# Scaling the last group's softmax rows tile by tile instead of all at once

## The chip, the cores and the metric

The kernel runs on all 8 cores of one Trainium2 chip, as one program with different data. The time is the device time of the slowest core in microseconds (us); a profile of one execution lists what each engine did and when. The engines are called PE (TensorE, matrix products; PEld is its weight load), DVE (VectorE), ACT (ScalarE), POOL (GpSimd) and SP (SyncE, which issues most transfers).

## The reference, cut to what matters

```python
x = L0_attn_hidden_states                       # (2, 512, 512), float32
x = x + 0.5 * ffn(layernorm(x))                 # gated FFN, width 1792
x = x + attn(layernorm(x), w_qkv, w_o)          # 32 heads, 8 key/value heads, head width 128
x = x + 0.5 * ffn(layernorm(x))                 # the same weights again

# inside attn, for each key/value head h and its 4 query heads g
scores = einsum('bqhgd,bkhd->bhgqk', q, k) * 128 ** -0.5
bias   = where(rel >= 0, -slope * sqrt(rel), -inf)   # rel = query position - key position
attn   = softmax(scores + bias)
out    = einsum('bhgqk,bkhd->bqhgd', attn, v)
return out @ w_o
```

## The kernel before, in words

Each core owns 128 of the 512 tokens of one batch element: of every block of 128 tokens its share of 32. The first FFN and the keys and values are computed for all 512 tokens of the batch element on each core; queries, attention output and the second FFN only for the core's own 128. Every float32 product is made of three products of rounded parts: each operand is split into a high part (a rounded copy, made by ACT) and a low part (the difference, made by DVE or POOL), so nearly everything on PE's input side passes through a cast on ACT and a subtraction on DVE or POOL.

Attention runs in `NG` = 8 groups, one for each key/value head with its four query heads. A group has four score tiles t = 0 to 3: 128 rows (4 heads x 32 own tokens of token block t) by 128(t+1) keys, as the mask is causal, so tile 3 is 128x512 and tile 0 is 128x128. The steps of a group, with the names used below:

- PE `score` (L869 to L871, L1009) writes a tile; DVE `bias_max` (L714) adds the bias and takes the row maximum; ACT `exp` (L505) makes the exponentials and, in a second small instruction, reads out the row sum into `row_sum`.
- DVE `scale_probs` (L721, L725) takes the reciprocals of the row sums and multiplies each tile, from tile 3 down to tile 0, in place (SBUF to SBUF).
- PE `turn_probs(g, n)` (L1024) transposes the scaled tiles into PSUM in three blocks n = 0, 1, 2 (4, 3 and 3 transposes). Block 0 needs all four tiles and takes them in the order 3, 2, 1, 0. ACT `pt_high` (L513, L514) makes the high part of each block, DVE `pt_low` (L730) the low part.
- PE `weigh_values` (L1039 to L1048) multiplies with the values, ACT `o_high` (L519) and DVE `o_low` (L736) split the result, and PE `project_out` (L1057 to L1061) multiplies with the output weights.

The order on each engine is written out by hand in a loop of rounds (`for i in ROUNDS`); each engine runs its own list strictly in order, and semaphores counted in the program tie the lists together. Round i does the scores of group i+1 and the transposes and value products of group i. Round 6 (`NG - 2`) prepares the last group, 7, round 7 finishes it. In round 6 DVE's list is: `bias_max` of tiles 3 and 2 of group 7, the low part of the values, `pt_low(6, 0)`, `pt_low(6, 1)`, `bias_max` of tiles 1 and 0, `pt_low(6, 2)`, `scale_probs(7)`, `o_low(6)`. ACT's list has `pt_high` of group 6 among the four exponentials of group 7, then the cast of the second output weight panel of group 6 (L442), then `o_high(6)`. PE's list ends the round with `weigh_values(6)` and begins the next with `turn_probs(7, 0)` and `turn_probs(7, 1)`, then one head of `project_out(6)`, `turn_probs(7, 2)`, a second head, `weigh_values(7)`, the remaining heads and `project_out(7)`.

Weights come in panels of 512 KB over SP's queue into a ring of five raw buffers; a panel's high part is cast by ACT (L442), its low part made by POOL (`low`, L374, 128x1024 elements SBUF to SBUF) or for some panels by DVE (L665). SP issues the next load into a raw buffer when the low part of the panel in it is done. After the last group come the row statistics (DVE, L623), and the second FFN.

The semaphores the change touches: `exp_done` counts exponentials (4 for each group), `inv_done` reciprocals (one for each group so far), `probs_ready` scaled tiles, which PE waits for tile by tile.

Of the kernel before, what the change touches and what calls it, by code (L numbers as in the profile page):

```python
# [19 lines left out]
QT = SEQ // P  # L20
# [6 lines left out]
NG, GH = 8, 4  # L27
# [26 lines left out]
def round_panels(i):  # L54

    g = i + 3
    early = [("o", i, 0)] if i == NG - 2 else []
    queries = [("q", g, 0), ("q", g, 1)] if g < NG else [("o", NG - 1, 0), ("o", NG - 1, 1)] if g == NG else []
    if i == NG - 2:
        queries = [("o", i, 1)]  # L60
    outs = [("o", i, 0), ("o", i, 1)] if 0 < i < NG - 2 else []
    keys = [("k", g // 2)] if g % 2 == 0 and g < NG else []
    values = [("v", g // 2)] if g % 2 == 0 and g < NG else []
    if i == NG - 1:
        values = [("gu2", 2, 0), ("gu2", 2, 1), ("d2", 2)]
    return early, queries, outs, keys, values
# [40 lines left out]
def macaron_program(nc, x_in, w_gu, w_d, ln_w, w_k, w_v, w_q, w_o, ident_in, dist_in, out):  # L107
    ctx = ExitStack()
    with ctx:
        def sem(name):  # L110
            return ctx.enter_context(nc.semaphore(name))
# [6 lines left out]
        def place(name, shape, dt, at=None):  # L118

            size = 4  # L120
            for n in shape[1:]:
                size *= n
            where = cursor[0] if at is None else at
            if at is None:
                cursor[0] += (size + 31) // 32 * 32
                assert cursor[0] <= base + arena_bytes, (name, cursor[0] - base, arena_bytes)
            return nc.alloc_sbuf_tensor_at(name, shape, dt, offset=where)
# [11 lines left out]
        row_sum = place("row_sum", [P, 2, QT], F32)  # L139
        row_inv = place("row_inv", [P, 2, QT], F32)  # L140
# [99 lines left out]
        def parts_to(idx):  # L240
# [18 lines left out]
        s_done, biased, exp_done, inv_done, probs_ready = (  # L259
            sem(n) for n in ("s_done", "biased", "exp_done", "inv_done", "probs_ready"))  # L260
# [359 lines left out]
        def _(dve):  # L620
# [38 lines left out]
            def low(panel):  # L659
                if panel not in LOW_ON_DVE:  # L660
                    return
                w = NUMBER[panel]
                hi, lo = panel_parts(panel)
                dve.wait_ge(high_done, w)
                dve.tensor_tensor(lo, raw[w % RING][:, :], f(hi), ALU.subtract).then_inc(low_dve_done, 1)  # L665
# [20 lines left out]
            def k_low(g):  # L686
                dve.wait_ge(k_hi_done, g + 1)
                dve.scalar_tensor_tensor(k_lo[:, :], pj_bank[JOB["k", g] % 2][:, :], -2.0 ** g, f(k_hi[:, :]), ALU.mult,
                                         ALU.subtract).then_inc(k_lo_done, 1)

            def q_low(g):
                dve.wait_ge(q_hi_done, g + 1)
                src = pj_bank[JOB["qt", g] % 2][:, :].rearrange("p (h t r) -> p t h r", h=GH, t=QT)
                view = lambda ap: ap.rearrange("p t (h r) -> p t h r", h=GH)
                dve.tensor_tensor(view(q_lo[:, :, :]), src[:, 1:, :, :], view(f(q_hi[:, :, :])),
                                  ALU.subtract).then_inc(q_lo_done, 1)

            def v_low(n):
                m, late = divmod(n, 2)
                dve.wait_ge(v_hi_done, n + 1)  # L700
                src = pj_bank[JOB["v", n] % 2]
                if late:
                    dve.tensor_tensor(v_lo[m % 2][:, 2, :], src[:, 0:2 * P], f(v_hi[m % 2][:, 2, :]),
                                      ALU.subtract).then_inc(v_lo_done, 1)
                else:
                    dve.tensor_tensor(v_lo[m % 2][:, 0:2, :], src[:, :], f(v_hi[m % 2][:, 0:2, :]),
                                      ALU.subtract).then_inc(v_lo_done, 1)

            def bias_max(g, t):

                u = QT * g + QT - 1 - t
                w = (t + 1) * P
                dve.wait_ge(s_done, u + 1)
                dve.tensor_tensor_reduce(scores[g % 2][:, SCORE_AT[t]:SCORE_AT[t + 1]], s_bank[u % 2][:, 0:w],  # L714
                                         dist[:, SEQ - w:SEQ], SCALE * 2.0 ** -g, 3e38, ALU.add, ALU.min,
                                         neg_max[:, g % 2, t:t + 1]).then_inc(biased, 1)

            def scale_probs(g):

                dve.wait_ge(exp_done, QT * (g + 1))  # L720
                dve.reciprocal(row_inv[:, g % 2, :], row_sum[:, g % 2, :]).then_inc(inv_done, 1)  # L721
                dve.wait_ge(inv_done, g + 1)
                for t in reversed(range(QT)):
                    s = scores[g % 2][:, SCORE_AT[t]:SCORE_AT[t + 1]]
                    dve.tensor_scalar(s, s, row_inv[:, g % 2, t:t + 1], None, ALU.mult).then_inc(probs_ready, 1)  # L725

            def pt_low(g, n):
                dve.wait_ge(pt_hi_done, 3 * g + n + 1)
                part = slice(PT_AT[n], PT_AT[n + 1])
                dve.tensor_tensor(pt_lo[g % 2][:, part], pt_bank[(3 * g + n) % 2][:, 0:PT_AT[n + 1] - PT_AT[n]],  # L730
                                  f(pt_hi[g % 2][:, part]), ALU.subtract).then_inc(pt_lo_done, 1)

            def o_low(g):
                src = o_bank[:, :].rearrange("p (t h r) -> p h t r", t=QT, h=GH)
                dve.wait_ge(o_hi_done, g + 1)
                dve.tensor_tensor(o_lo[g % 2][:, :, :, :], src, f(o_hi[g % 2][:, :, :, :]),  # L736
                                  ALU.subtract).then_inc(o_lo_done, 1)
# [60 lines left out]
            for i in ROUNDS[1:]:  # L798
                if i < NG - 1:
                    bias_max(i + 1, 3)  # L800
                    bias_max(i + 1, 2)
                if i + 1 < NG:

                    v_low(i + 1)
                if i >= 0:
                    pt_low(i, 0)
                    pt_low(i, 1)
                if i < NG - 1:
                    bias_max(i + 1, 1)
                    bias_max(i + 1, 0)  # L810
                if i >= 0:
                    pt_low(i, 2)
                if i == -1:
                    q_low(i + 2)
                if i < NG - 1:
                    scale_probs(i + 1)
                if i >= 0:
                    o_low(i)
                if 0 <= i < NG - 2:
                    q_low(i + 2)  # L820
                if i + 2 < NG:
                    k_low(i + 2)
                for panels in round_panels(i):
                    for panel in panels:
                        if panel != ("d2", 2):
                            low(panel)
# [40 lines left out]
        def _(pe):  # L867
# [27 lines left out]
            def rows_ready(signal, idx, k):  # L895

                starts = [ks.start for _, ks in turn_parts(idx)]
                if k in starts:
                    pe.wait_ge(signal, parts_to(idx - 1) + starts.index(k) + 1)
# [387 lines left out]
```

## Time and profile before

| | |
|---|---|
| device time, median of the runs | 306.09 us (lowest 305.77) |
| profiled execution: span of the slowest core (core 4) | 303.4 us (cores: 300.6 to 303.4) |
| between that span and the median | 2.7 us |
| busy in the span: PE, ACT, POOL, DVE | 293.3, 161.9, 154.6, 142.7 us |
| DMA | 42.01 MB, mean 138 GB/s |

The page gives the profiled execution's own time as its span, from the first to the last instruction; what lies around it is in the runs' times alone. Times in the rows are counted from the span's start on the slowest core. A busy time says how long instructions of an engine were under way; what an engine waits for is read from a row's bracket, which gives the idle time before an instruction and the instruction that ended it.

### The profile page before, as it was taken

The page shows a single profiled execution, that of the slowest core. Times are in us where ns is not written, and L with a number is a line of the kernel's source. Part 1 is how long each engine was busy: PE and PEld are TensorE (multiplying, and loading weights), DVE is VectorE, ACT ScalarE, POOL GpSimd, SP SyncE. Part 2 cuts the span into 40 slices and gives each one's busy share as a digit, 9 for nine tenths or more (in the row PEclk, how much of TensorE's full clock was granted, in tenths as well). Part 3 has the DMA queues.
Part 4 walks back from the last instruction along what each step waited for, and adds up shares of the span by engine and source line. Part 5 has one row for each costly group of instructions (what it writes and reads, how often), then busy time and mean ns, then how long its engine had stood idle before and what let it go on. Part 6 is the DMA issues. An engine that isn't in the chain of part 4 may idle for free.

```text
span 303.4 us, 4071 instructions; the slowest of 8 cores (300.6 to 303.4 us)
## 1 busy us (share of the span) xinstructions
PE 293.3 (97%) x1540; PEld 250.5 (83%) x1540; DVE 142.7 (47%) x273; ACT 161.9 (53%) x306; POOL 154.6 (51%) x85
## 2 busy tenths in 40 slices
PE   6699999999999999999999999999999997999996
PEld 6599888888888888878888898888989896877875
DVE  1836301111111112683455665366645457478783
ACT  1545413233545442245695767757775666648551
POOL 0735906366585853236098096807953465217500
PEclk9699999999999999999999999999999999999999
DMA  6964523314363654002145348351737063254920
GB/s 164 298 240 138 177 102 91 117 55 112 119 202 140 189 158 138 3 0 78 62 129 174 114 123 267 104 202 64 241 120 258 12 214 134 69 159 167 264 104 35
DMA packets 12259, 42.01 MB, mean 138 GB/s; under 512 B 1360, under 2 KB 1744, under 8 KB 12240
## 3 DMA queue, kind: packets, MB, share of 16 engines
q1 hardware_dynamic: 11952, 41.42, 43.3%
q10 hardware_dynamic: 288, 0.33, 0.5%
q8 instruction: 12, 0.20, 0.2%
q14 instruction: 7, 0.06, 0.1%
HBM read 41.48 MB, written 0.26 MB: 138 GB/s over the span
## 4 chain that ended last, share of the span: by engine, by line
PE 86%; DMA 4%; DVE 4%; ACT 3%; POOL 2%; issue 1%; ACTq 0%; POOLq 0%
PE bank L869 22%; PE bank L871 22%; PE bank L870 22%; PE bank L1024 3%; DMA x_own<-x_dram 2%; DMA raw<-w_d_dram 2%; PE bank L1057 2%; PE bank L1061 2%; PE bank L1058 2%; PE bank L877 1%; PE bank L983 1%; PE bank L892 1%; PE bank L1039 1%; PE bank L878 1%; PE bank L881 1%; PE bank L1047 1%
## 5 line engine op out<-in xcount | busy, mean ns | idle before, releaser
L374 POOL TENSOR_TENSOR gu_lo<-raw,gu_hi 128x1024 fp32r<-128x1024 f32 x17 | 42.3, 2487 | 54.1 <-ACT gu_hi L442 54.1
L374 POOL TENSOR_TENSOR wq_lo<-raw,wq_hi 128x1024 fp32r<-128x1024 f32 x16 | 38.4, 2420 | 37.3 <-ACT wq_hi L442 37.3
L869 PE MATMUL bank<-n_hi,gu_hi 128*128 128x512 f32 (+1 forms) x116 | 43.2, 373 | 0.0
L870 PE MATMUL bank<-n_lo,gu_hi 128*128 128x512 f32 (+1 forms) x116 | 43.1, 371 | 0.0
L871 PE MATMUL bank<-n_hi,gu_lo 128*128 128x512 f32 (+1 forms) x116 | 43.0, 371 | 0.0
L672 DVE TENSOR_TENSOR hf<-bank,silu 128x512 f32<-128x512 f32 x14 | 9.7, 691 | 66.6 <-ACT silu L468 66.6
L468 ACT ACTIVATE silu<-bank 128x512 f32<-128x512 f32 x14 | 8.4, 598 | 48.7 <-PE bank L871 48.7
L869 PE MATMUL bank<-d_hi,h_hi 128*128 128x512 f32 (+1 forms) x72 | 28.3, 393 | 0.0
L871 PE MATMUL bank<-d_hi,h_lo 128*128 128x512 f32 (+1 forms) x72 | 27.6, 384 | 0.0
L870 PE MATMUL bank<-d_lo,h_hi 128*128 128x512 f32 (+1 forms) x72 | 27.6, 383 | 0.0
L869 PEld LDWEIGHTS bank<-n_hi,gu_hi 128*128 128x128 f32 x116 | 22.0, 190 | 3.7
L870 PEld LDWEIGHTS bank<-n_lo,gu_hi 128*128 128x128 f32 x116 | 22.0, 190 | 3.7
L871 PEld LDWEIGHTS bank<-n_hi,gu_lo 128*128 128x128 f32 x116 | 21.9, 189 | 3.8
L442 ACT CAST gu_hi<-raw 128x1024 fp32r<-128x1024 f32 x23 | 23.8, 1049 | 1.2 <-DMA raw<-w_gu_dram 1.0
L505 ACT ACTIVATE scores<-scores,neg_max 128x512 f32<-128x512 f32 (+3 forms) x32 | 17.8, 559 | 6.4 <-DVE neg_max L714 6.3
L730 DVE TENSOR_TENSOR pt_lo<-bank,pt_hi 128x512 fp32r<-128x512 f32 (+2 forms) x24 | 13.3, 556 | 14.8 <-ACT pt_hi L514 14.6
L714 DVE CUSTOM_DVE_ANT_0 scores<-bank,dist 128x512 f32<-128x512 f32 (+3 forms) x32 | 14.4, 486 | 12.4 <-PE bank L871 12.4
L725 DVE TENSOR_SCALAR scores<-scores,row_inv 128x512 f32<-128x512 f32 (+3 forms) x32 | 18.3, 636 | 0.3
L869 PE MATMUL bank<-wv_hi,n_hi 128*128 128x256 f32 x64 | 18.1, 284 | 0.0
L870 PE MATMUL bank<-wv_lo,n_hi 128*128 128x256 f32 x64 | 18.1, 283 | 0.0
L871 PE MATMUL bank<-wv_hi,n_lo 128*128 128x256 f32 x64 | 18.1, 283 | 0.0
L374 POOL TENSOR_TENSOR wo_lo<-raw,wo_hi 128x1024 fp32r<-128x1024 f32 x7 | 16.9, 2411 | 0.0
(178 smaller groups left out, 747.9 us busy)
## 6 DMA issues: line engine op xcount, KB each, us to landing
raw<-w_gu_dram SPq DMA_DIRECT2D x24, 512.0 KB, 4.2
raw<-w_q_dram SPq DMA_DIRECT2D x16, 512.0 KB, 4.5
raw<-w_o_dram SPq DMA_DIRECT2D x16, 512.0 KB, 4.7
raw<-w_d_dram SPq DMA_DIRECT2D x12, 512.0 KB, 5.3
raw<-w_k_dram SPq DMA_DIRECT2D x4, 512.0 KB, 4.4
raw<-w_v_dram SPq DMA_DIRECT2D x4, 512.0 KB, 4.0
x_others<-x_dram SPq DMA_DIRECT2D x2, 256.0 KB, 8.4
x_others<-x_dram ACTq DMA_DIRECT2D x1, 256.0 KB, 6.2
```

The costliest lines, as they stand in the source:

```text
L374: pool.tensor_tensor(lo, raw[w % RING][:, :], f(hi), ALU.subtract).then_inc(low_pool_done, 1)
L442: act.copy(panel_parts(panel)[0], raw[w % RING][:, :]).then_inc(high_done, 1)
L468: act.activation(silu[c % 2][:, :], ffn_g[c % 2][:, :], ACT.Silu).then_inc(silu_done, 1)
L505: act.activation(s, s, ACT.Exp, bias=neg_max[:, g % 2, t:t + 1], scale=-1.0, accum_out=row_sum[:, g % 2, t:t + 1]).then_inc(exp_done, 1)
L672: dve.tensor_tensor(hf[c % 2][:, :], ffn_u[c % 2][:, :], silu[c % 2][:, :], ALU.mult).then_inc(h_done, 1)
L714: dve.tensor_tensor_reduce(scores[g % 2][:, SCORE_AT[t]:SCORE_AT[t + 1]], s_bank[u % 2][:, 0:w], dist[:, SEQ - w:SEQ], SCALE * 2.0 ** -g, ...
L725: dve.tensor_scalar(s, s, row_inv[:, g % 2, t:t + 1], None, ALU.mult).then_inc(probs_ready, 1)
L730: dve.tensor_tensor(pt_lo[g % 2][:, part], pt_bank[(3 * g + n) % 2][:, 0:PT_AT[n + 1] - PT_AT[n]], f(pt_hi[g % 2][:, part]), ALU.subtract) ...
L869: pe.matmul(dst, w_hi, m_hi, start=first, stop=False)
L870: pe.matmul(dst, w_hi, m_lo, start=False, stop=False)
L871: return pe.matmul(dst, w_lo, m_hi, start=False, stop=last)
L1024: ins = pe.transpose(dst[:, at * P:(at + 1) * P], scores[g % 2][:, SCORE_AT[t] + j * P:SCORE_AT[t] + (j + 1) * P], ident[:, :])
```

## The change

The scaling of group 7 alone is cut in three. Tile 3 is scaled between `pt_low(6, 0)` and `pt_low(6, 1)`, tile 2 behind `bias_max` of tiles 1 and 0 and ahead of `pt_low(6, 2)`, tiles 1 and 0 where all four were scaled before. Each part waits for the exponentials it needs (29, 30 and 32 instead of 32 for all), takes the reciprocals of its own row sums, and waits for its own reciprocal. The other groups keep one step.

```diff
-            def scale_probs(g):
-
-                dve.wait_ge(exp_done, QT * (g + 1))
-                dve.reciprocal(row_inv[:, g % 2, :], row_sum[:, g % 2, :]).then_inc(inv_done, 1)
-                dve.wait_ge(inv_done, g + 1)
-                for t in reversed(range(QT)):
+            def scale_probs(g, low=0, high=QT, order=1):
+
+                dve.wait_ge(exp_done, QT * g + QT - low)
+                tiles = slice(low, high)
+                dve.reciprocal(row_inv[:, g % 2, tiles], row_sum[:, g % 2, tiles]).then_inc(inv_done, 1)
+                dve.wait_ge(inv_done, g + order)
+                for t in reversed(range(low, high)):
                     s = scores[g % 2][:, SCORE_AT[t]:SCORE_AT[t + 1]]
                     dve.tensor_scalar(s, s, row_inv[:, g % 2, t:t + 1], None, ALU.mult).then_inc(probs_ready, 1)
...
                     pt_low(i, 0)
+                    if i == NG - 2:
+                        scale_probs(NG - 1, QT - 1, QT, 1)
                     pt_low(i, 1)
                 if i < NG - 1:
                     bias_max(i + 1, 1)
                     bias_max(i + 1, 0)
+                if i == NG - 2:
+                    scale_probs(NG - 1, QT - 2, QT - 1, 2)
                 if i >= 0:
                     pt_low(i, 2)
                 if i == -1:
                     q_low(i + 2)
-                if i < NG - 1:
+                if i < NG - 2:
                     scale_probs(i + 1)
+                elif i == NG - 2:
+                    scale_probs(NG - 1, 0, QT - 2, 3)
                 if i >= 0:
                     o_low(i)
```

## Rows read from the trace of the kernel before

**Rows 1.** The page's part 4: the chain of waits, shares of the span by engine.

```profile
PE 86%; DMA 4%; DVE 4%; ACT 3%; POOL 2%; issue 1%; ACTq 0%; POOLq 0%
```

**Rows 2.** Busy us of each engine in a stretch, with instructions, clock, DMA share, GB/s.

```profile
255.00:257.40 2.40, 0.62 (x5) 0.33 (x4) 2.40 (x2) 0.59 (x1) 2.18 (x1) 1.00 0.00 0
...
280.00:303.40 23.40, 20.66 (x100) 16.60 (x98) 15.64 (x21) 10.45 (x16) 5.45 (x2) 1.00 0.45 140
```

**Rows 3.** Timeline of PE, 254 to 260: start, duration, line, operation, idle before.

```profile
254.61 0.36 PE L1047 MATMUL bank<-pt_lo,v_hi 128*128 128x256 f32 x1
...
255.05 0.49 PE L1024 MATMUL bank<-ident,scores 128*128 128x128 f32 x3
255.27 0.27 PE L1024 MATMUL bank<-ident,scores 128*128 128x128 f32 x1
257.32 0.66 PE L1024 MATMUL bank<-ident,scores 128*128 128x128 f32 x4 [1.78 <-DVE scores L725]
...
259.05 0.55 PE L1024 MATMUL bank<-ident,scores 128*128 128x128 f32 x3
```

**Rows 4.** Timeline of DVE, 250 to 259, in small windows so that each scaling stands alone.

```profile
250.06 0.69 DVE L730 TENSOR_TENSOR pt_lo<-bank,pt_hi 128x512 fp32r<-128x512 f32 x1
...
251.73 0.56 DVE L730 TENSOR_TENSOR pt_lo<-bank,pt_hi 128x384 fp32r<-128x384 f32 x1 [0.98 <-ACT pt_hi L514]
...
252.76 0.42 DVE L730 TENSOR_TENSOR pt_lo<-bank,pt_hi 128x256 fp32r<-128x256 f32 x1
253.69 0.18 DVE L721 RECIPROCAL row_inv<-row_sum 128x4 f32<-128x4 f32 x1 [0.51 <-ACT scores L505]
253.90 0.49 DVE L725 TENSOR_SCALAR scores<-scores,row_inv 128x512 f32<-128x512 f32 x1
254.30 0.41 DVE L725 TENSOR_SCALAR scores<-scores,row_inv 128x384 f32<-128x384 f32 x1
254.63 0.35 DVE L725 TENSOR_SCALAR scores<-scores,row_inv 128x256 f32<-128x256 f32 x1
254.89 2.37 DVE L725 TENSOR_SCALAR scores<-scores,row_inv 128x128 f32<-128x128 f32 x1
...
258.30 0.69 DVE L730 TENSOR_TENSOR pt_lo<-bank,pt_hi 128x512 fp32r<-128x512 f32 x1 [0.44 <-ACT pt_hi L514]
258.91 0.55 DVE L730 TENSOR_TENSOR pt_lo<-bank,pt_hi 128x384 fp32r<-128x384 f32 x1
```

**Rows 5.** Timeline of POOL, 246 to 262.

```profile
249.46 2.41 POOL L374 TENSOR_TENSOR wo_lo_over_n<-raw,wo_hi_over_n 128x1024 fp32r<-128x1024 f32 x1 [2.83 <-ACT wo_hi_over_n L442]
254.68 2.51 POOL L374 TENSOR_TENSOR wo_lo_over_n<-raw,wo_hi_over_n 128x1024 fp32r<-128x1024 f32 x1 [2.81 <-ACT wo_hi_over_n L442]
```

**Rows 6.** Timelines of POOL and of DVE around the scaling of group 1.

```profile
158.49 2.38 POOL L374 TENSOR_TENSOR wv_lo<-raw,wv_hi 128x1024 fp32r<-128x1024 f32 x1
...
158.86 0.18 DVE L721 RECIPROCAL row_inv<-row_sum 128x4 f32<-128x4 f32 x1 [0.51 <-ACT scores L505]
159.07 2.09 DVE L725 TENSOR_SCALAR scores<-scores,row_inv 128x512 f32<-128x512 f32 x1
161.08 0.41 DVE L725 TENSOR_SCALAR scores<-scores,row_inv 128x384 f32<-128x384 f32 x1
```

**Rows 7.** Timeline of ACT, 250 to 259: row sums, output cast, casts of transposed blocks.

```profile
250.55 0.19 ACT L505 ACTIVATION_READ_ACCUMULATOR scores<-scores,neg_max 128x1 f32 x1
...
253.47 0.19 ACT L505 ACTIVATION_READ_ACCUMULATOR scores<-scores,neg_max 128x1 f32 x1
...
255.25 0.59 ACT L519 CAST o_hi<-bank 128x512 fp32r<-128x512 f32 x1 [0.65 <-PE bank L1048]
257.69 0.97 ACT L514 CAST pt_hi<-bank 128x512 fp32r<-128x512 f32 x2 [1.85 <-PE bank L1024]
```

**Rows 8.** The chain that ended last, in order of time, 257 to 304: start, duration, what.

```profile
267.24 0.62 DVE stat L623
...
283.08 5.59 DMA raw<-w_d_dram
```

## The prediction

> **What bounds the kernel now.** I read the page's part 4 first: in the chain of waits TensorE (PE) holds 86% [rows 1], so almost anything that does not hold up PE is free. What one change to the softmax of the last group can be worth must therefore be read from the places where PE stands still. Next comes the table by stages [rows 2]: in 255.00 to 257.40 us PE is busy 0.62 of 2.40 us, at a granted clock of 1.00 (the full level, 2.4 GHz). PE's own timeline names the cause [rows 3]: three transposes of the last group's probabilities start from 255.05 to 255.27, the fourth (tile 0) only at 257.32, after 1.78 us of idleness released by VectorE's scaling at L725. The seven other cores have the same line with 1.77 or 1.78 us, so the slowest core is no exception.
>
> VectorE's timeline shows that this is not an amount of work [rows 4]: the reciprocal starts at 253.69 and the first scaling takes 0.49 us, yet all four last until 257.26. Tile 0, the narrowest (128x128), takes 2.37 us where tile 2 (128x384) takes 0.41. The reason stands on another engine: GpSimd (POOL) begins a split of an output weight panel (L374) at 254.68 and ends at 257.19 [rows 5]. Tile 0's scaling, issued at 254.89, comes after that start and ends when POOL does; tile 1's, issued at 254.63, came before. Group 1 shows it for another tile: scaling issued at 159.07 under a POOL split of 158.49 to 160.87 takes 2.09 us instead of 0.49, and the next VectorE instruction starts at 161.08, 0.21 us after POOL's end; the reciprocal at 158.86, in the same split, takes its usual 0.18 [rows 6]. So a scaling that finds POOL at work waits for its end; a reciprocal or a PSUM subtraction does not (the one at 250.06 keeps 0.69 us inside the split of 249.46 to 251.87 [rows 4, 5]).
>
> **The change, part by part.** Nothing moves on SP's, POOL's or ScalarE's (ACT) queue and no transfer is added. On VectorE, one reciprocal becomes three (0.21 us from its start to the scaling behind it [rows 4]) and the four scalings go to three places. I follow VectorE in its new order.
>
> Tile 3. Its exponential's sum is read out until 250.74 [rows 7], after the subtraction of 250.06; VectorE wakes 0.03 us after the sum in the old order (253.66 to 253.69), so reciprocal at 250.77, scaling at 250.98. POOL's split lasts to 251.87, so the scaling waits; with group 1's 0.21 the next instruction starts at 252.08. This is the price of the change: the subtraction for the second transposed block, 251.73 before, is 0.35 us late. The two bounds are 0 (no wait: scaling over by 251.47, before 251.73) and 0.54 (a full 0.40 after POOL's end, at 252.27); I take 0.35, since rows 6 show this very tile under a split.
>
> The Trainium skill, SBUF — State Buffer, section "SBUF: two separate sides", says that VectorE in a two-port mode and GpSimd take one port pair exclusively, the first to start holding it for its whole instruction. Read strictly that is 0.54 where the row gives 0.35, an argument against moving tile 3 under POOL's split; both leave the sum as it is, but by the stricter one the third subtraction below has 0.35 of cover left, not 0.54.
>
> Queued behind tile 3: that subtraction and the two bias steps (1.03 together, 251.73 to 252.76 [rows 4]) now last from 252.08 to 253.11. ACT's last two exponentials, which wait for those steps, move by the same 0.35: the last sum is out at 254.01 instead of 253.66. ACT's cast of the weight panel follows in order, and POOL's split behind it, which began 1.02 us after the last sum (253.66 to 254.68), goes from 255.03 to 257.54 [rows 5, 7].
>
> Tile 2. Reciprocal at 253.11, scaling at 253.32, 0.33 us (254.30 to 254.63 [rows 4]): 253.65; POOL is idle. The third subtraction moves from 252.76 to 253.65 and ends at 254.07 with its 0.42. PE multiplies by its result at 254.61 [rows 3]: covered by 0.54 us. Without that cover each late tenth would be a tenth of PE. (The second subtraction, 252.08 plus its 0.56, is over by 252.64 and has more.)
>
> Tiles 1 and 0. The sum is out at 254.01, VectorE free at 254.07: reciprocal 254.07, scalings at 254.28 and 254.54 (0.26 apart, 254.63 to 254.89 [rows 4]), the last over by about 254.9. POOL starts at 255.03: this time the scalings win, by 0.49 us from issue to issue. In the old order tile 0 lost by 0.21 (254.89 against 254.68), because all four stood behind the last exponential.
>
> PE. It still arrives at 255.05, as the split of the values' work is unchanged. The third transpose starts at 255.27, 0.22 after the first, so the fourth follows at 255.38 instead of 257.32: 1.94 us earlier. What is late next? ACT's cast of group 6's output runs 255.25 to 255.84; the cast of the first transposed block is due 0.37 after the fourth transpose (257.32 to 257.69 [rows 3, 7]), at 255.75, and starts at the latest at 255.84. On VectorE the subtraction of that output, hidden before behind tile 0, now waits for ACT's 255.84 and runs 255.87 to 256.48 (0.61 to the next start, 258.30 to 258.91 [rows 4]). The subtraction of the first transposed block starts 0.61 after that block's cast (257.69 to 258.30), at 256.45 at the latest, so it finds VectorE busy until 256.48: 0.12 later than 258.30 moved by 1.94. PE waits for it before the transposes of 259.05 (0.75 behind 258.30 [rows 3, 4]): now 257.23. **1.82 us** are left. POOL's second panel, 0.35 later at 257.54, is asked for by the third and fourth head of group 6's output, behind the transposes of 257.23, one head's product and the whole value product: covered. SP's load into the raw buffer that this panel frees also goes out 0.35 later; it is a panel of the last FFN, which starts behind the statistics of 267.24 [rows 8]: covered.
>
> After that every link (output cast, two weight casts, VectorE's split, the statistics, the last FFN) is started by the one before it [rows 8], so I let the 1.82 through. The sum is against the profiled execution: span 303.4, so 301.58; 2.7 us lie between that span and the median of the runs, 306.09. I keep them: 306.09 - 1.82 = 304.27, **304.3 us**. A measurement of this kernel tells about 2% from no change, 6.1 us; this gain, 0.6%, is far under it.
>
> **Rivals.** A, the forecast, 304.3; its own range is 303.7 to 304.9: the two lowest times shown lie 0.32 apart, the gain may be 1.94, and the 0.35 may reach PE.
>
> B, slower: tile 0 loses to POOL again. It decides if VectorE's chain is over 0.49 us later than summed. Tile 0 then waits to 257.54 instead of 257.19, so PE gets 0.35 us less than now: 306.4. For it: three more stops on VectorE's queue, one of them under POOL. Against: POOL's start is tied to the last exponential (1.02 us after its sum), tile 0 is now issued 0.53 after it.
>
> C, the gain is lost in the last FFN. For: from 280.00 PE is busy 20.66 of 23.40 us, and a weight load of 5.59 us stands in the chain [rows 2, 8]. Against: the DMA engines are busy 0.45 of that stage, and the load is released by a POOL split, that by an ACT cast, and those move too. Lost wholly: 306.1; by half: 305.2.
>
> D, the change does not do what it says: tile 0's scaling is long for another reason than POOL, and stays so. It would be released no earlier, and the 0.35 comes on top: 306.4. Against: rows 6.
>
> **How the numbers follow.** A 0.74; C 0.13, half of it under 305.6; B 0.07; D 0.03; something that no row shows 0.03, of which 0.01 faster and 0.02 slower by over 2%. The range 303.4 to 305.6 holds A with 0.3 us for a lower base and the half-lost C: about 0.8. All named cases lie within 2%: faster 0.01, same 0.97, slower 0.02.
>
> **What would show it.** PE's fourth transpose at L1024 straight behind the third, without the 1.78 us; tile 3's scaling 1.1 us long under POOL's split, the three others 0.3 to 0.4 us; POOL's second split 0.35 us later; the transposes of 259.05 1.8 us earlier; the same 1.8 at the statistics (267.24) and at the end. Tile 0 at over 2 us means B or D, the 1.8 at the statistics but not at the end means C. The prediction is wrong if the time is not under 305.6, or if the gain comes from anywhere but that gap.

## The result and the profile after

The changed kernel takes 302.77 us (median of 4 runs, 302.55 to 303.02), the kernel before 305.93 in that comparison; the ratio is 0.9918, with a 95% interval of 0.9890 to 0.9946. Two later comparisons of the same pair, over more runs, gave 0.9935 (0.9909 to 0.9960) and 0.9936 (0.9913 to 0.9959). One execution of the kernel before took 334.75 us: the medians of 306.09 and 305.93 count it, the ratios leave out executions in which a die was disturbed, so 0.9918 is not the quotient of the two medians. The forecast was 304.3 us, 1.82 us under a base of 306.09 (a ratio of 0.9941), with a range of 303.4 to 305.6. So the direction held, and so did the size of the gain: 0.9941 lies inside all three intervals. The time itself lies 0.6 us below the range; why is told below.

The profile after is of a slowest core with another number, 3 instead of 4, and its clock of rows is shifted: PE's first score product of group 7 starts at 246.12 us here and at 247.58 us in the trace before. What comes ahead of it is unchanged code. I use that product as the zero of the last stretch; adding 1.46 us to a time of the following rows makes it comparable with [rows 3 to 8]. The stretch ends where VectorE starts the row statistics. Both ends in the trace before (PE, then VectorE):

```profile
247.58 0.40 PE L869 MATMUL bank<-k_hi,q_hi 128*128 128x512 f32 x1
...
267.16 0.69 DVE L623 BATCH_NORM_STATS2 stat<-bank 128x6 f32<-128x512 f32 x1
```

PE's timeline after (columns as in [rows 3]):

```profile
246.12 0.40 PE L876 MATMUL bank<-k_hi,q_hi 128*128 128x512 f32 x1
...
253.15 0.36 PE L1054 MATMUL bank<-pt_lo,v_hi 128*128 128x256 f32 x1
253.35 0.40 PE L1055 MATMUL bank<-pt_hi,v_lo 128*128 128x512 f32 x1
253.59 0.93 PE L1031 MATMUL bank<-ident,scores 128*128 128x128 f32 x7
...
255.75 0.55 PE L1031 MATMUL bank<-ident,scores 128*128 128x128 f32 x3
```

The three and four transposes of [rows 3] have become one run of seven: the bracket with 1.78 us of idleness is gone. In the 2.40 us that answer to the gap of [rows 2] PE is now busy 2.30 instead of 0.62:

```profile
253.54:255.94 2.40, 2.30 (x15) 1.71 (x14) 1.53 (x3) 1.46 (x3) 2.38 (x1) 1.00 0.02 7
```

VectorE's and POOL's timelines after, against [rows 4, 5]:

```profile
249.31 0.16 DVE L722 RECIPROCAL row_inv<-row_sum 128x1 f32<-128x1 f32 x1
249.50 1.19 DVE L726 TENSOR_SCALAR scores<-scores,row_inv 128x512 f32<-128x512 f32 x1
250.62 0.54 DVE L731 TENSOR_TENSOR pt_lo<-bank,pt_hi 128x384 fp32r<-128x384 f32 x1
...
251.64 0.15 DVE L722 RECIPROCAL row_inv<-row_sum 128x1 f32<-128x1 f32 x1
251.82 0.42 DVE L726 TENSOR_SCALAR scores<-scores,row_inv 128x384 f32<-128x384 f32 x1
252.15 0.42 DVE L731 TENSOR_TENSOR pt_lo<-bank,pt_hi 128x256 fp32r<-128x256 f32 x1
252.55 0.17 DVE L722 RECIPROCAL row_inv<-row_sum 128x2 f32<-128x2 f32 x1
252.75 0.35 DVE L726 TENSOR_SCALAR scores<-scores,row_inv 128x256 f32<-128x256 f32 x1
253.02 0.28 DVE L726 TENSOR_SCALAR scores<-scores,row_inv 128x128 f32<-128x128 f32 x1
254.41 0.69 DVE L737 TENSOR_TENSOR o_lo<-bank,o_hi 128x512 fp32r<-128x512 f32 x1 [1.11 <-ACT o_hi L519]
255.02 1.15 DVE L731 TENSOR_TENSOR pt_lo<-bank,pt_hi 128x512 fp32r<-128x512 f32 x2
...
248.00 2.42 POOL L374 TENSOR_TENSOR wo_lo_over_n<-raw,wo_hi_over_n 128x1024 fp32r<-128x1024 f32 x1 [2.98 <-ACT wo_hi_over_n L442]
253.53 2.38 POOL L374 TENSOR_TENSOR wo_lo_over_n<-raw,wo_hi_over_n 128x1024 fp32r<-128x1024 f32 x1 [3.12 <-ACT wo_hi_over_n L442]
...
263.85 0.68 DVE L623 BATCH_NORM_STATS2 stat<-bank 128x6 f32<-128x512 f32 x1
```

Tile 0 is issued at 253.02, 0.51 us ahead of POOL's second split, and takes 0.28 us instead of 2.37. Tile 3 pays for it with 1.19 us under the first split (248.00 to 250.42). From the first score product to the statistics the last row gives 263.85 - 246.12 = 17.73 us; before it was 19.57 to 19.58 on seven cores and 19.56 on one, after it is 17.73 or 17.74 on all eight: **1.84 us**.

### The profile page after: what moved, and what is told of

Read it like the earlier page. It is cut to its first block, busy times and chain, and to the rows that moved or that the text cites. A ratio compares the mean times of both kernels' runs of the same rounds, so it can differ in the third digit from the quotient of the medians.

```text
span 300.8 us, 4073 instructions; the slowest of 8 cores (298.2 to 300.8 us)
## 1 busy us (share of the span) xinstructions
PE 292.6 (97%) x1540; PEld 250.0 (83%) x1540; DVE 139.5 (46%) x275; ACT 161.5 (54%) x306; POOL 154.8 (51%) x85
## 4 chain that ended last, share of the span: by engine, by line
PE 88%; DMA 4%; DVE 3%; ACT 2%; POOL 2%; issue 1%; ACTq 0%; POOLq 0%
PE bank L876 23%; PE bank L878 22%; PE bank L877 22%; PE bank L1031 3%; DMA raw<-w_d_dram 2%; PE bank L1064 2%; PE bank L1068 2%; PE bank L1065 2%; DMA x_own<-x_dram 2%; PE bank L1046 1%; PE bank L1054 1%; PE bank L884 1%; PE bank L990 1%; PE bank L899 1%; PE bank L885 1%; PE bank L888 1%
## 5 line engine op out<-in xcount | busy, mean ns | idle before, releaser
L442 ACT CAST wq_hi<-raw 128x1024 fp32r<-128x1024 f32 x16 | 16.2, 1067 | 0.0
```

The lines of the kernel that those rows point to most:

```text
L442: act.copy(panel_parts(panel)[0], raw[w % RING][:, :]).then_inc(high_done, 1)
```

## The experiments

Theory L says that the change removed one wait, tile 0's wait for POOL. Rival W says that the scaling taken out from behind the last exponential is what counts; rival S, that the larger gain of the first comparison comes from something more. All kernels but one start from the changed kernel.

**again: the changed kernel once more.**

> The changed kernel, unaltered. Its profile shows the statistics 17.73 us after the first score product of group 7 on every core, against 19.57 before: 1.84 us. Theory L (the lock: only tile 0's wait behind POOL's split was removed): the ratio to the kernel before settles near 1 - 1.84/305.9 = 0.994, and a larger gain in a single comparison (302.77 against 305.93, 3.2 us) is spread from the start of the program, which the change does not touch. Rival S (the change gives something more that the stretch from group 7 to the statistics does not hold): the ratio stays near 0.990, and a stretch other than that one is shorter on every core.

Measured: ratio 0.9935 (0.9909 to 0.9960); 17.72 to 17.74 us on every core. The mean over the eight cores' spans and the runs that the ratio counts is 299.86 us against 301.71 of the kernel before in that comparison: 1.85 us less. S falls: averaged over the cores, the whole program is shorter by what the last stretch lost. The slowest of eight cores scatters more, and the larger part of the scatter arises at the start. Here is the stretch from 8 to 20 us of the two profiled slowest cores, core 4 before and core 3 after (busy times as in [rows 2], then the granted clock):

```profile
8.00:20.00 12.00, 9.74 (x60) 9.37 (x61) 8.45 (x17) 5.74 (x9) 7.31 (x10) 0.72 0.99 316
```

```profile
8.00:20.00 12.00, 10.21 (x71) 9.84 (x71) 8.55 (x16) 6.51 (x11) 6.70 (x9) 0.86 0.98 315
```

In unchanged code the one did 60 products at a granted clock of 0.72, the other 71 at 0.86. Their first score products of group 7 are already 1.46 us apart. From the statistics to the end of the span the cores differ again, by 0.9 us in the trace before (36.24 to 37.10) and by 1.6 us in this run's (35.90 to 37.48).

**cast_late: one step as before, POOL's split later.** The only experiment on the kernel before.

```diff
                 if i >= 0:
                     pt_high(i, 0)
+                if i == NG - 1:
+                    high(("o", NG - 2, 1))
...
-                if i:
+                if i and i != NG - 2:
                     for panel in queries:
                         high(panel)
```

> The kernel before with its one-step scaling; only ACT's cast of the second output panel of group 6 is moved from behind the last exponential to behind the first transposed block of group 7, so that POOL's split starts at about 257 us in the old clock of the rows instead of 254.7. Theory L: tile 0's scaling takes about 0.3 us instead of 2.37, the 1.78 us gap of PE ahead of the fourth transpose is gone, and the statistics come about 17.8 us after the first score product of group 7 (19.57 before, 17.73 with the three steps); time about 304.1. Rival W (the work: the gap closes only when the scaling of tiles 3 and 2 is taken out from behind the last exponential): the gap and 19.57 stay; time about 305.9.

Measured: ratio 0.9899 (0.9849 to 0.9950, 6 runs). The four scalings now last 1.27 us together, and POOL comes after them (VectorE, POOL and PE of this kernel; first score product at 247.56):

```profile
253.66 0.18 DVE L723 RECIPROCAL row_inv<-row_sum 128x4 f32<-128x4 f32 x1 [0.51 <-ACT scores L505]
253.88 1.27 DVE L727 TENSOR_SCALAR scores<-scores,row_inv 128x512 f32<-128x512 f32 x4
...
257.32 2.39 POOL L374 TENSOR_TENSOR wo_lo_over_n<-raw,wo_hi_over_n 128x1024 fp32r<-128x1024 f32 x1 [5.48 <-ACT wo_hi_over_n L442]
...
255.03 0.93 PE L1026 MATMUL bank<-ident,scores 128*128 128x128 f32 x7
```

The statistics start at 265.29, 17.73 us after the first product: the changed kernel's figure to the hundredth, with all of the scaling behind the last exponential. W falls. The cast on ACT moved here together with POOL's split; the next experiment leaves ACT's order alone. The Trainium skill, SBUF — State Buffer, section "Who interferes with whom", says that of VectorE in a two-port mode and GpSimd whoever issues first has the shared ports for the whole instruction; this trace agrees on that order, as the same scaling of tile 0 took 2.37 us behind POOL's start and fits into 1.27 us with three others ahead of it.

**third_late: the third step behind POOL's start.** The step of tiles 1 and 0 comes after the subtraction of group 6's output.

```diff
-                elif i == NG - 2:
-                    scale_probs(NG - 1, 0, QT - 2, 3)
                 if i >= 0:
                     o_low(i)
+                if i == NG - 2:
+                    scale_probs(NG - 1, 0, QT - 2, 3)
```

> The changed kernel with its third step (tiles 1 and 0) moved behind the subtraction of group 6's output, so that it is asked for at about 256.5 us in the clock of the rows, under POOL's second split (255.0 to 257.5). Theory L: tile 1's scaling takes about 1 us and ends with POOL, PE's fourth transpose starts near 257.9, later than before the change, and the statistics come about 20.1 us after the first score product; time about 306.4. Rival W: both scalings take about 0.3 us each, the fourth transpose starts near 257.2 and the statistics come at about 19.4; time about 305.7.

Measured: ratio 1.0042 (1.0014 to 1.0070), 306.77 us: slower than the kernel before. The slowest core, 7 (first score product at 246.51; VectorE, POOL, PE):

```profile
255.60 0.82 DVE L726 TENSOR_SCALAR scores<-scores,row_inv 128x256 f32<-128x256 f32 x1
256.35 0.28 DVE L726 TENSOR_SCALAR scores<-scores,row_inv 128x128 f32<-128x128 f32 x1
...
253.93 2.35 POOL L374 TENSOR_TENSOR wo_lo_over_n<-raw,wo_hi_over_n 128x1024 fp32r<-128x1024 f32 x1 [3.13 <-ACT wo_hi_over_n L442]
...
253.99 0.38 PE L1031 MATMUL bank<-ident,scores 128*128 128x128 f32 x2
256.48 0.85 PE L1031 MATMUL bank<-ident,scores 128*128 128x128 f32 x5 [2.11 <-DVE scores L726]
```

Tile 1 ends 0.14 us after POOL's split, as L has it, and PE is idle 2.11 us, now ahead of the third transpose, tile 1's. The fourth transpose stands 10.15 to 10.23 us after the first product on the eight cores (9.74 before, 7.80 in the changed kernel). The statistics, expected at 20.1, come at 19.98 and 19.99 on two cores, but at 21.38 to 21.44 on six. The stages show why (256.40 to 259.00, columns as in [rows 2]; first core 3, one of the two, then core 1, one of the six):

```profile
256.40:259.00 2.60, 2.60 (x17) 2.34 (x16) 0.47 (x2) 0.54 (x2) 0.00 (x0) 1.00 0.08 32
...
256.40:259.00 2.60, 2.60 (x9) 2.13 (x9) 0.71 (x2) 0.54 (x2) 0.00 (x0) 0.50 0.14 57
```

Behind the gap core 1 runs at the lower level of the granted clock, 1.2 GHz, and does nine products where core 3 does seventeen. On all six this stretch or the next shows 0.50 to 0.70, on the other two both show 1.00. That costs about 1.4 us on top of the gap. Behind the 1.78 us gap of the kernel before, the granted clock stayed at 1.00 on all eight cores; core 4:

```profile
257.40:262.30 4.90, 4.90 (x28) 4.11 (x29) 2.04 (x4) 1.68 (x5) 0.00 (x0) 1.00 0.33 107
```

**two_steps: a smaller margin, one tile more behind the last exponential.**

```diff
-                if i == NG - 2:
-                    scale_probs(NG - 1, QT - 2, QT - 1, 2)
...
-                    scale_probs(NG - 1, 0, QT - 2, 3)
+                    scale_probs(NG - 1, 0, QT - 1, 2)
```

> The changed kernel with two steps: tile 3 alone early, tiles 2, 1 and 0 behind the last exponential. By the rows tile 0 is then issued 0.83 us after the last exponential's sum and POOL's split starts 1.02 us after it, a margin of 0.19 us instead of 0.49. Theory L: any margin above nothing is as good as a large one, so the statistics come at 17.7 to 17.8 us as with three steps, time as the changed kernel. Rival W: the gain is in proportion to the scaling taken out, so with one tile left behind more the fourth transpose and the statistics are about 0.3 us later. If the margin is not there, tile 0 waits to the end of POOL's split, and the statistics come at about 19.9.

Measured: ratio 0.9940 (0.9912 to 0.9969). VectorE and POOL (first score product at 247.12):

```profile
253.75 0.88 DVE L726 TENSOR_SCALAR scores<-scores,row_inv 128x384 f32<-128x384 f32 x3
...
254.35 0.28 DVE L726 TENSOR_SCALAR scores<-scores,row_inv 128x128 f32<-128x128 f32 x1
...
254.53 2.38 POOL L374 TENSOR_TENSOR wo_lo_over_n<-raw,wo_hi_over_n 128x1024 fp32r<-128x1024 f32 x1 [3.13 <-ACT wo_hi_over_n L442]
```

Tile 0 wins by 0.18 us, and the statistics come at 17.72 or 17.73 us on every core, not 0.3 later. This margin is as good as the 0.51 us of the changed kernel.

**split_all: three steps in every group but the first.**

```diff
-                    if i == NG - 2:
-                        scale_probs(NG - 1, QT - 1, QT, 1)
+                    if i < NG - 1:
+                        scale_probs(i + 1, QT - 1, QT, 2 * i + 1)
...
-                if i == NG - 2:
-                    scale_probs(NG - 1, QT - 2, QT - 1, 2)
+                if 0 <= i < NG - 1:
+                    scale_probs(i + 1, QT - 2, QT - 1, 2 * i + 2)
...
-                if i < NG - 2:
-                    scale_probs(i + 1)
-                elif i == NG - 2:
-                    scale_probs(NG - 1, 0, QT - 2, 3)
+                if i == -1:
+                    scale_probs(0)
+                elif i < NG - 1:
+                    scale_probs(i + 1, 0, QT - 2, 2 * i + 3)
```

> The changed kernel with the three steps in groups 1 to 7 instead of group 7 alone. Theory L: in the other groups PE has projections to do between the value product and the next transposes, so a scaling that waits for POOL ends nothing there: from the first score product of group 0 to that of group 7 it stays at 106.06 us (106.03 to 106.10 in every trace so far), the statistics stay 17.73 us after the latter, time as the changed kernel. Rival W: each of the six other groups gives back part of what it scales late, up to 1.8 us each where tile 0 waits, so the 106.06 shrinks by more than 1 us.

Both theories missed: ratio 1.0041 (1.0014 to 1.0069), some 3 us slower than the changed kernel. From the first score product of group 0 to that of group 7 it is not 106.06 us but 108.10 or 108.11 on three cores and 109.69 to 109.75 on five. The timelines of core 0 in round 0 (VectorE, POOL, PE):

```profile
154.04 2.67 DVE L726 TENSOR_SCALAR scores<-scores,row_inv 128x512 f32<-128x512 f32 x1
156.63 0.55 DVE L731 TENSOR_TENSOR pt_lo<-bank,pt_hi 128x384 fp32r<-128x384 f32 x1
...
157.84 1.31 DVE L726 TENSOR_SCALAR scores<-scores,row_inv 128x384 f32<-128x384 f32 x1
159.07 0.41 DVE L731 TENSOR_TENSOR pt_lo<-bank,pt_hi 128x256 fp32r<-128x256 f32 x1
...
154.03 2.40 POOL L374 TENSOR_TENSOR wk_lo<-raw,wk_hi 128x1024 fp32r<-128x1024 f32 x1
156.39 2.55 POOL L374 TENSOR_TENSOR wv_lo<-raw,wv_hi 128x1024 fp32r<-128x1024 f32 x1
...
157.23 0.45 PE L1054 MATMUL bank<-pt_lo,v_hi 128*128 128x384 f32 x1 [0.35 <-DVE pt_lo L731]
159.54 0.38 PE L1054 MATMUL bank<-pt_lo,v_hi 128*128 128x256 f32 x1 [1.40 <-DVE pt_lo L731]
```

Tile 3 waits for one POOL split, tile 2 for the next, and the subtractions queued behind them hold PE up in the value product. All eight cores have these two waits, of 0.35 to 0.38 and 1.40 or 1.41 us, and PE has no other from 138 to 250 us. What parts the five cores from the three is the granted clock: behind the waits it falls on each of the five (core 0: 0.60 from 159.40 to 162.80) and stays at 1.00 on each of the three. The early steps are free only where the subtractions behind them have slack; in round 6 they had 0.54 us by the forecast's sum, in round 0 POOL works through two splits back to back. In the five groups after that PE waited for nothing in the kernel before either, so there is nothing to win.

**early_gu: the same wait one stage later.**

```diff
+                if i == NG - 1:
+                    high(values[0])
                 if i >= 0:
                     o_high(i)
...
-                for panel in values:
+                for panel in values[1 if i == NG - 1 else 0:]:
                     high(panel)
```

> The changed kernel with one more edit at the next place where VectorE meets POOL: ACT casts the first gate/up panel of the last FFN in its idle 1.95 us ahead of the cast of group 7's output instead of behind it, so POOL's split of it starts about 2.4 us earlier and is over when VectorE's own split (L665, 2.59 us, two SBUF inputs) ahead of the statistics is issued. Theory L (extended: this subtraction with both inputs in SBUF waits for POOL as the scaling does): VectorE's split takes 1.2 to 1.4 us, the statistics start when PE's last product ends, about 17.3 us after the first score product of group 7 instead of 17.73; time 0.4 us under the changed kernel or a little more. Rival: the subtraction is long for another reason, 2.59 us and 17.73 stay.

In the changed kernel VectorE's split ends at 263.93, 1.09 us after POOL's (260.44 to 262.84), and the statistics stand behind it (clock of the rows after):

```profile
261.34 2.59 DVE L665 TENSOR_TENSOR gu_lo<-raw,gu_hi 128x1024 fp32r<-128x1024 f32 x1 [1.20 <-ACT gu_hi L442]
```

Measured on VectorE and POOL (first score product at 247.26):

```profile
261.54 1.23 DVE L667 TENSOR_TENSOR gu_lo<-raw,gu_hi 128x1024 fp32r<-128x1024 f32 x1 [0.25 <-ACT gu_hi L442]
264.56 0.70 DVE L625 BATCH_NORM_STATS2 stat<-bank 128x6 f32<-128x512 f32 x1 [1.80 <-PE bank L1070]
...
259.04 2.40 POOL L374 TENSOR_TENSOR gu_lo<-raw,gu_hi 128x1024 fp32r<-128x1024 f32 x1 [1.98 <-ACT gu_hi L442]
```

The subtraction takes 1.23 instead of 2.59 us, the statistics wait for PE alone and start at 17.30 or 17.31 us on all eight cores instead of 17.73. The Trainium skill, SBUF — State Buffer, section "Who interferes with whom", says that a VectorE instruction with two SBUF inputs contends with a GpSimd instruction that reads SBUF; this pair of traces agrees. The ratio to the kernel before is 0.9933 (0.9899 to 0.9968), that of the changed kernel beside it 0.9936: the trace shows 0.43 us up to the statistics, the runs cannot tell it from nothing.

**again2: the changed kernel beside the last two.**

> The changed kernel, unaltered, beside the two others on the same chip, to compare their times with. Theory L: ratio to the kernel before near 0.994. Rival S: near 0.990.

Measured: 0.9936 (0.9913 to 0.9959), with 17.73 us on all cores, as L has it.

## Why the prediction was right and where it was not

**The cause** was right and is shown by cast_late: without any splitting, moving POOL's work out of the way gives the whole 1.84 us; third_late, with ACT's and POOL's order as in the changed kernel, brings the wait back. Rival D is out, as tile 0 takes 0.28 us; C is out, as the mean core span fell by 1.85 us.

**VectorE's order** came out as summed, in the old clock: the step behind tile 3 at 252.08 (forecast 252.08), tile 2's reciprocal at 253.10 (253.11), the third subtraction at 253.61 (253.65), tile 0 at 254.48 (254.54), POOL's second split at 254.99 (255.03). The row of group 1 under POOL's split [rows 6] gave tile 3's price, 0.35 us late, where the bounds were 0 and 0.54.

**What is late next** came out too: the subtraction of group 6's output at 255.87 (255.87), that of the first transposed block at 256.48 (256.48), PE's transposes behind it at 257.21 (257.23). So 1.82 us was forecast and 1.84 measured.

**The base was mis-sized.** The step "2.7 us lie between that span and the median of the runs, 306.09. I keep them" set a span from one execution against a median from others. The runs after list both for the same execution: 302.55 and 300.8, 302.74 and 300.9, 302.80 and 301.0, 303.02 and 301.2, so 1.75 to 1.84 us lie around the slowest span. With 1.8 the profiled execution before took 303.4 + 1.8 = 305.2 us, not 306.09, and the same gain leads to 303.4. The 306.09 was the middle of only three executions (305.77, 306.09, 334.75); over the 23 executions of the kernel before that the ratio of the next comparison counts, the median is 305.06. The remaining 0.4 to 0.6 us to the medians of 302.77 and 302.96 I put down to the scatter of the slowest core, which no run isolates; the range had credited a lower base with 0.3 us. The range should have been drawn around the gain and then around a base with the scatter of the start in it.

**Rival B was under-priced.** Its mechanism is real, as third_late shows: tile 0 behind POOL makes the kernel slower than before. I gave it 306.4, from 0.35 us more of the same gap. A gap of 2.11 us cost 1.4 us more on six cores, because the granted clock fell behind it, where it had stayed at 1.00 behind the 1.78 us gap before. Why it falls on some cores and not on others, no run shows.

**The cover of the third subtraction** held in round 6, and split_all shows the price where it does not: 1.40 us of PE for one late subtraction, besides the clock.

## What to carry to other kernels

A short instruction with a very long duration is a wait: look on the other engines, here POOL, for a long instruction that began just before it and ends with it, and then change which of the two is issued first; here moving either of them did it, and a margin of 0.18 us did as well as one of 0.51. Splitting work into earlier pieces puts each piece in front of something else in an in-order queue, so check each place for its own wait: the split that wins 1.84 us in the last group costs 2.0 to 3.7 us in round 0, where group 1 is scaled. Count a gain from a fixed event inside the same trace, and take the base from the same execution.

## What the runs showed of the hardware that I had not expected

- PE's granted clock fell from 1.00 to the lower level (0.50 to 0.70 as the mean of a stretch) behind a gap of 2.11 us on six of eight cores, in the same program and at the same place, while two cores kept 1.00; behind the gap of 1.78 us before, all eight kept 1.00. The fall cost about 1.4 us, two thirds of the gap itself. In split_all it fell on five of eight cores behind waits of 0.35 and 1.40 us, and cost 1.6 us.
- Most of the difference between the cores arises in the first 20 us: with identical code the granted clock from 8 to 20 us was 0.72 to 1.00 from core to core, and the first score product of group 7 came between 244.65 and 247.58 us in the trace before. The time from there to the statistics is the same on all cores within 0.02 us; the last stretch, from the statistics to the end, adds 0.9 us of scatter there.
